# The middle stage of a fused two-layer decoder block as one program over its groups

### Which function is being tuned?

```python
x = x + _L0_attn_ref(...)            # first part
x = x + _L0_xattn_ref(...)           # second part (attention, recurrence, a dense unit)
x = x + _L0_ffn_ref(_layernorm(x), w_red, wg, W1, b1, W2, b2)
x = x + _L1_attn_ref(_layernorm(x), wq, wk, wv, wo, W1, b1, theta, theta_bias, alpha, gamma, beta)
x = x + _L1_xattn_ref(...)           # last two parts, the second stage
x = x + _L1_ffn_ref(...)

# _L0_ffn_ref, per token
gates = softmax((x @ w_red) @ wg_n.T); scores = max(gates); idx = argmax(gates)
h = gelu(x @ W1[idx] + b1[idx], approximate=False)
o = (h @ W2[idx] + b2[idx]) * scores

# _L1_attn_ref, per chunk of 64 tokens and head. In the call of this kernel x has sequences of
# 64 tokens, so each is one chunk that starts from W = W1
lr = sigmoid(xk @ theta + theta_bias); eta = token_eta * lr / 64
Z1 = xk @ W + b;  x_hat = (Z1 - mean) / std
grad_output = g * x_hat + be - (xv - xk);  gxh = grad_output * g
grad_x = (64 * gxh - sum(gxh) - x_hat * sum(gxh * x_hat)) / (64 * std)
Wn = W - (eta * xk)^T @ grad_x;  bn = b - sum(eta * grad_x)
Zq = xq @ Wn + bn
out = (xq + g * (Zq - mean2) / std2 + be) @ wo
```

### What was edited?

The eight blocks and their barriers become one block: `for g in range(-1, GROUPS + 1)` emits, on each engine, parts of group g's fast-weight layer, of group g+1's gate choice and experts, and of group g-1's output product in a fixed order. Semaphores are never cleared inside it; counts grow with the group (`at(name, k, n)`). `unit`, `sqr`, `grad`, `fw_A` and the small statistics get a second buffer, used by tile parity. Expert inputs use 2 PSUM banks (before 4), the routing rows 1 bank (before 3), the hidden buffers a ring of 2 (before 4), the head products 3 banks (before 4), and ScalarE copies out both queries and keys (before: VectorE the keys). The output product takes four tiles at once (before three and then one). The unread products and the copies `x_cur <- x_next` and `x_all <- x_cur` are gone.

```diff
-    def idle_products_tensor(b, count):
-        for n in range(count):
-            nc.tensor.matmul(bank(b), w["sel"][:, 0, :], w["fw_b_rows"][:, 0:512], start=True, stop=True)
...
+    def at(name, k, n=None):
+        return k * PER[name] + (PER[name] if n is None else n)
+    units = (unit, w["fw_b"][:, :])
+    sqrs = (sqr, w["fw_gbe"][:, :])
+    grads = (grad, w["fw_o"][:, :, :].rearrange("r p c -> r (p c)"))
+    SAs = (SA, m.sb("fw_A_2", [P, H, SEQ], m.stack_c))
+    SUM_BANK, ROW_BANK, BACK_BANK, LN4_BANK, LR_BANK, Y_BACK_BANK, Y_BANK, CHOICE_BANK = 3, 2, 2, 1, 4, 5, 6, 7
+    HEAD_BANKS = (4, 5, 6)
...
+    def y_first_tensor(pe, S, k):
+        pe.wait_ge(S["fw_unit2"], at("fw_unit2", k))
+        nc.tensor.matmul(bank(Y_BANK), w["fw_qo"][:, :], xT[:, :], start=True, stop=False).then_inc(S["y_first"], 1)
...
+    def expert_input_tensor(pe, S, k, e, c):
+        i = EC * e + c
+        if i >= 2:
+            pe.wait_ge(S["moe0_act"], at("moe0_act", k, i - 1))
...
+        nc.tensor.matmul(bank(i % 2), w["moe0_w1"][:, e, c * P:(c + 1) * P], expert_xT, start=True, stop=True)\
+            .then_inc(S["moe0_pre"], 1)
+    def expert_gelu_scalar(act, S, k, e, c):
+        act.wait_ge(S["moe0_pre"], at("moe0_pre", k, i + 1))
+        if e >= 2:
+            act.wait_ge(S["moe0_used"], at("moe0_used", k, i - 2 * EC + 1))
+        nc.scalar.activation(expert_hid[:, e % 2, c, :], bank(i % 2), ACT.Gelu, bias=w["moe0_b1"][:, e, c:c + 1])\
+            .then_inc(S["moe0_act"], 1)
+    def weight_rows_tensor(pe, S, k, e):
+        if e >= 1:
+            pe.wait_ge(S["moe0_scaled"], at("moe0_scaled", k, EC * e))
...
+        nc.tensor.matmul(bank(ROW_BANK), w["sel"][:, e, :], cwT_parts[:, :], start=True, stop=True)\
+            .then_inc(S["moe0_cw_rows"], 1)
...
+    def head_scalar(act, S, k, j):
+        act.wait_ge(S["fw_heads"], at("fw_heads", k, j + 1))
+        nc.scalar.activation((fw_qT if j % 2 == 0 else fw_kT)[:, j // 2, :], bank(HEAD_BANKS[j % 3]), ACT.Copy)\
+            .then_inc(S["fw_heads_sb"], 1)
...
+    def zq_step_tensor(pe, S, k, t):
+        pe.wait_ge(S["fw_A"], at("fw_A", k, t + 1))
+        pe.wait_ge(S["fw_step"], at("fw_step", k, t + 1))
+        for h in range(H):
+            for b in range(2):
+                rows = slice(b * SEQ, (b + 1) * SEQ)
+                mm = nc.tensor.matmul(pair[3][rows, h * TD:(h + 1) * TD], SAs[t % 2][rows, h, :],
+                                      grads[t % 2][rows, h * TD:(h + 1) * TD], start=False, ...)
+        mm.then_inc(S["fw_zq"], 1)
+    def zq_turn_tensor(pe, S, k, t):
+        pe.wait_ge(S["fw_unit2"], at("fw_unit2", k, t + 1))
...
             @block.tensor
             def _(pe):
+                for g in range(-1, GROUPS + 1):
+                    y_first_tensor(pe, S, g - 1)
+                    sum_back_tensor(pe, S, g)
+                    y_tensor(pe, S, g - 1, (0, 1, 2))
+                    y_tensor(pe, S, g - 1, (3, 4, 5))
+                    turn_of(pe, S, "ln4", g, LN4_BANK)
+                    y_tensor(pe, S, g - 1, (6, 7))
+                    rates_tensor(pe, S, g)
+                    z_tensor(pe, S, g, 0)
+                    y_back_tensor(pe, S, g - 1)
+                    hidden_turn_tensor(pe, S, g + 1)
+                    t_tensor(pe, S, g, 0)
+                    head_tensor(pe, S, g, 0)
...
+                    head_tensor(pe, S, g, 15)
+                    z_tensor(pe, S, g, 2)
+                    key_query_tensor(pe, S, g, 0)
+                    zq_tensor(pe, S, g, 0)
+                    zq_step_tensor(pe, S, g, 0)
+                    t_tensor(pe, S, g, 2)
+                    z_tensor(pe, S, g, 3)
+                    key_query_tensor(pe, S, g, 1)
+                    zq_tensor(pe, S, g, 1)
+                    zq_step_tensor(pe, S, g, 1)
+                    zq_turn_tensor(pe, S, g, 0)
+                    t_tensor(pe, S, g, 3)
+                    expert_input_tensor(pe, S, g + 1, 0, 0)
+                    key_query_tensor(pe, S, g, 2)
+                    zq_tensor(pe, S, g, 2)
+                    zq_step_tensor(pe, S, g, 2)
+                    zq_turn_tensor(pe, S, g, 1)
+                    weights_turn_tensor(pe, S, g + 1)
+                    expert_input_tensor(pe, S, g + 1, 0, 1)
+                    key_query_tensor(pe, S, g, 3)
+                    weight_rows_tensor(pe, S, g + 1, 0)
+                    biases_tensor(pe, S, g + 1)
+                    zq_tensor(pe, S, g, 3)
+                    zq_step_tensor(pe, S, g, 3)
+                    zq_turn_tensor(pe, S, g, 2)
+                    zq_turn_tensor(pe, S, g, 3)
+                    expert_input_tensor(pe, S, g + 1, 1, 0)
...
+                    expert_output_tensor(pe, S, g + 1, 7, 1)
...
         finish_phase(nc, S)
-        for g in range(GROUPS - 1):
-            middle_stage(S, g, g + 1)
-        middle_stage(S, GROUPS - 1, None)
```

More of the change, by code:

```diff
@@ new lines, in moments_of @@
+    def moments_of(dve, S, tag, k, src, ready):
+        if not real(k):
+            return
+        stats, mean_var, logvar, rs = norms[tag]
+        dve.wait_ge(S[ready], at(ready, k))
+        for t in range(GT):
+            nc.vector.bn_stats(stats[:, t, :], src[:, t, :]).then_inc(S[f"{tag}_stats"], 1)
+        for t in range(GT):
+            dve.wait_ge(S[f"{tag}_stats"], at(f"{tag}_stats", k, t + 1))
+            nc.vector.bn_aggr(mean_var[:, t, :], stats[:, t, :]).then_inc(S[f"{tag}_moments"], 1)
@@ new lines, in rstd_of, with unit_of @@
+    def rstd_of(act, S, tag, k):
+        if not real(k):
+            return
+        stats, mean_var, logvar, rs = norms[tag]
+        act.wait_ge(S[f"{tag}_moments"], at(f"{tag}_moments", k))
+        nc.scalar.activation(logvar[:, :], mean_var[:, :, 1], ACT.Ln, bias=m.eps5[:, 0:1]).then_inc(S[f"{tag}_logvar"], 1)
+        act.wait_ge(S[f"{tag}_logvar"], at(f"{tag}_logvar", k))
+        nc.scalar.activation(rs[:, :], logvar[:, :], ACT.Exp, scale=-0.5).then_inc(S[f"{tag}_rstd"], 1)
+    def unit_of(dve, S, tag, k, src, other, other_k):
+        if not real(k):
+            return
+        stats, mean_var, logvar, rs = norms[tag]
+        dve.wait_ge(S[f"{tag}_rstd"], at(f"{tag}_rstd", k))
+        if real(other_k):
+            dve.wait_ge(S[f"{other}_turned"], at(f"{other}_turned", other_k))
+        for t in range(GT):
+            nc.vector.tensor_scalar(x_norm[:, t, :], src[:, t, :], mean_var[:, t, 0:1], rs[:, t:t + 1],
+                                    ALU.subtract, ALU.mult).then_inc(S[f"{tag}_unit"], 1)
@@ new lines, in turn_of, with fast_input_scalar @@
+    def turn_of(pe, S, tag, k, b):
+        if not real(k):
+            return
+        for t in range(GT):
+            pe.wait_ge(S[f"{tag}_unit"], at(f"{tag}_unit", k, t + 1))
+            tr = nc.tensor.transpose(bank(b)[:, t * P:(t + 1) * P], x_norm[:, t, :], ident[:, :])
+        tr.then_inc(S[f"{tag}_turned"], 1)
+    def fast_input_scalar(act, S, k):
+        if not real(k):
+            return
+        act.wait_ge(S["ln4_turned"], at("ln4_turned", k))
+        if k >= 1:
+            act.wait_ge(S["y_first"], at("y_first", k - 1))
+        nc.scalar.activation(xT[:, :], bank(LN4_BANK), ACT.Copy).then_inc(S["ln4_T"], 1)
@@ L2048, in fast_tensor, with rates_tensor @@
+    def rates_tensor(pe, S, k):
+        if not real(k):
+            return
+        pe.wait_ge(S["ln4_T"], at("ln4_T", k))
+        for t in range(GT):
+            mm = nc.tensor.matmul(bank(LR_BANK)[:, t * H:(t + 1) * H], xT[:, t * P:(t + 1) * P], w["fw_lr"][:, :],
                                   start=True, stop=True)
         mm.then_inc(S["fw_lr"], 1)
[L2051 to L2143, removed]
@@ new lines, in y_first_tensor, with y_tensor @@
+    def y_first_tensor(pe, S, k):
+        if not real(k):
+            return
+        pe.wait_ge(S["fw_unit2"], at("fw_unit2", k))
+        nc.tensor.matmul(bank(Y_BANK), w["fw_qo"][:, :], xT[:, :], start=True, stop=False).then_inc(S["y_first"], 1)
+    def y_tensor(pe, S, k, pairs):
+        if not real(k):
+            return
+        pe.wait_ge(S["fw_turned_sb"], at("fw_turned_sb", k))
+        for p in pairs:
+            mm = nc.tensor.matmul(bank(Y_BANK), w["fw_go"][:, p, :], fw_qT[:, p, :], start=False, stop=(p == PAIRS - 1))
+        if pairs[-1] == PAIRS - 1:
+            mm.then_inc(S["fw_y"], 1)
@@ new lines, in hidden_turn_tensor, with hidden_added_vector @@
+    def hidden_turn_tensor(pe, S, k):
+        if not real(k):
+            return
+        pe.wait_ge(S["h_cur"], at("h_cur", k))
+        for t in range(GT):
+            tr = nc.tensor.transpose(bank(CHOICE_BANK)[:, t * P:(t + 1) * P], h_cur[:, t * P:(t + 1) * P], ident[:, :])
+        tr.then_inc(S["hid0_back"], 1)
+    def hidden_added_vector(dve, S, k):
+        if not real(k):
+            return
+        dve.wait_ge(S["hid0_back"], at("hid0_back", k))
+        if k >= 1:
+            dve.wait_ge(S["moe0_added"], at("moe0_added", k - 1))
```

(187 more changed lines are left out.)

657 lines of the change are left out of this document (443 added, 214 removed).

### What did one profiled run look like?

One profiled execution on the slowest core, in us unless ns is written; L12 is line 12 of the kernel. 1 busy time (PEld: TensorE's weight loads), 2 busy tenths in 40 slices (PEclk: granted clock), 3 DMA queues, 4 the chain that ended last, 5 costly groups with the idle time before them and its releaser, 6 DMA issues. The chain is left out here.

```text
span 2712.3 us, 39874 instructions
## 1 busy us (share of the span) xinstructions
PE 2120.3 (78%) x15433; PEld 1299.7 (48%) x15433; DVE 1639.1 (60%) x3401; ACT 1115.4 (41%) x1915; POOL 675.8 (25%) x424
## 2 busy tenths in 40 slices
PE   2587877778889949797979788887879647788887
PEld 1465555655568834544444444444444434344443
DVE  3688787887535554646463646455554557666663
ACT  2477666776444413232323332332333223434432
POOL 1467554665200010313030303121221200000000
PEclk8677788877799969898989989898989868889999
DMA  2000000000050000000000000000000000000000
GB/s 67 5 4 7 7 7 5 4 7 7 1 137 7 1 1 0 1 0 1 1 1 1 1 1 1 1 1 1 1 1 1 5 4 5 15 9 8 8 4 8
DMA packets 40539, 23.64 MB, mean 9 GB/s; under 512 B 17648, under 2 KB 36896, under 8 KB 40352
## 3 DMA queue, kind: packets, MB, share of 16 engines
q1 hardware_dynamic: 40352, 21.10, 3.0%
HBM read 18.99 MB, written 2.10 MB: 8 GB/s over the span
## 5 line engine op out<-in xcount | busy, mean ns | idle before, releaser
L2297 POOL TENSOR_TENSOR arena<-arena,fw_g 128x1024 f32<-128x1024 f32 x32 | 75.4, 2355 | 612.8 <-DVE arena L2273 612.8
L2453 DVE TENSOR_TENSOR arena<-arena,lower_banks 128x512 f32<-128x512 f32 x128 | 86.8, 683 | 94.7 <-ACT arena L2444 94.7
L2117 PE MATMUL upper_banks<-arena,fw_A 64*64 64x64 f32 x2048 | 85.7, 253 | 73.8 <-DVE arena L2264 73.8
L1881 DVE TENSOR_TENSOR arena<-arena,lower_banks 128x512 f32<-128x512 f32 x96 | 66.1, 688 | 126.0 <-ACT arena L1869 122.0
L426 ACT ACTIVATE arena<-upper_banks 128x512 f32<-128x512 f32 x192 | 107.2, 592 | 81.2 <-PE upper_banks L397 51.6
L2444 ACT ACTIVATE arena<-lower_banks,moe_b 128x512 f32<-128x512 f32 x128 | 87.8, 687 | 121.5 <-PE lower_banks L2434 119.7
L539 POOL TENSOR_TENSOR score_mha<-score_mha,row_max_mha 128x1024 f32<-128x1024 f32 x64 | 121.4, 1902 | 56.0 <-DVE row_max_mha L477 56.0
L2434 PE MATMUL lower_banks<-c_xT,moe_w 128*128 128x512 f32 x256 | 128.3, 616 | 0.0
L397 PE MATMUL upper_banks<-ident,score_mha 128*128 128x128 f32 x512 | 107.7, 357 | 24.5 <-ACT score_mha L523 14.3
L2460 PE MATMUL upper_banks<-arena,moe_w 128*128 128x512 f32 x256 | 123.9, 598 | 3.7 <-DVE arena L2453 3.7
L2117 PEld LDWEIGHTS upper_banks<-arena,fw_A 64*64 64x64 f32 x2048 | 81.0, 166 | 95.2 <-issue 95.2
(11 more groups left out here) (451 smaller groups left out, 5496.6 us busy)
## 6 DMA issues: line engine op xcount, KB each, us to landing
ctx_cur<-in_ctx_dram SPq DMA_DIRECT2D x16, 256.0 KB, 3.4
moe_w<-in_L_ffn_W_dram SPq DMA_DIRECT2D x2, 1024.0 KB
out_dram<-arena SPq DMA_DIRECT2D x8, 256.0 KB, 2.3
arena<-in_mask_Bx1x1xS_ff_dram SPq DMA_DIRECT2D x16, 64.0 KB, 2.7
arena<-in_L_xattn_lstm_w_dram SPq DMA_DIRECT2D x1, 512.0 KB, 4.8
hid_w<-in_L_xattn_ffn_w_dram SPq DMA_DIRECT2D x2, 256.0 KB, 3.0
hid_w<-in_L_xattn_w_dram SPq DMA_DIRECT2D x2, 256.0 KB
fw_q<-in_L_attn_wq_dram SPq DMA_DIRECT2D x1, 512.0 KB
```

The lines of the kernel that those rows point to most:

```text
L2117: mm = nc.tensor.matmul(pair[3][rows, h * TD:(h + 1) * TD], SA[rows, h, :], grad[rows, h * TD:(h + 1) * TD], start=False, stop=(b == 1 and ...
L2453: nc.vector.tensor_tensor(hid, hid, bank(ROW_BANK), ALU.mult).then_inc(S["moe1_scaled"], 1)
```

### How fast was the old version?

| | before |
|---|---|
| median of 3 runs | 2712.02 us |
| profiled execution, its own time | 2713.97 us |
| its span | 2712.3 us |
| PE busy (TensorE) | 2120.3 us, 78% |
| DVE busy (VectorE) | 1639.1 us, 60% |
| ACT busy (ScalarE) | 1115.4 us, 41% |
| POOL busy (GpSimd) | 675.8 us, 25% |
| granted TensorE clock, mean | 0.86 of full speed |

### Did it help?

Faster: a run takes 8.3% less time than it did.

The kernel after takes 2484.93 us, the median of 4 runs (2483.59 to 2485.88), against 2710.99 us of the kernel before beside it (2706.32 to 2712.52). The ratio is 0.9168, with a 95% interval of 0.9153 to 0.9184.

What follows compares the result with a forecast made beforehand. TensorE was taken to bound the middle stage: start 46 us, seven periods 784, last group 77 and output 10 give 917 us instead of 1160. The saving of 243 us gives 2470 us, range 2410 to 2560 us.

Steps and rivals of the forecast that it cites:

- waits and lower clock: Middle stage, each period: fixed queues, one PSUM pair for Zq and the last transposes still leave about 13 us.
- The size of the period: Middle stage, steady state: one group every 112 us after the change, against 143.0 us before.
- 98.5 us of TensorE's work at the higher clock: One group: 71.4 us for 83 products, 7 for bf16 ones, 15 for steps, key-query products and transposes, 5 for the rest.
- The uncovered start: Start of the middle stage: 46 us that nothing overlaps, choice 16 and experts 30.
- The last group and its output: End of the middle stage: a last group without experts, 77 us, and its output, 10 us.
- VectorE, near 73 us, has room: Middle stage, each period of 112 us: VectorE has about 73 us of work, so it has room.
- one PSUM pair for Zq and the last transposes: Fast-weight tiles: with fixed queues, these should still leave about 13 us of waits and lower clock per period.
- TensorE then bounds the stage: Middle stage: with waits filled and the barrier dropped, TensorE sets the period, with 98.5 us of work per group.
- The slower kernel that the forecast named: Expert part alternates, fixed orders block other engines: period 145 us, about 2760 us; chance of slower 0.04.

### Why was the prediction right, and where a term was off?

**The main cause.** The change saves 226 us because work of other tiles and other groups stands in TensorE's queue where it used to wait. A group in the steady state falls from 143.0 to 113.4 us: 14.6 us of TensorE's waits and 15.0 us of its busy time, 8.0 of them the 34 unread products; the other 7 are the higher clock (0.97 for 0.92) and the wider output product, which were not told apart. With the single program kept, but each group's parts put apart, the kernel took 2674.49 us, so the overlap of groups carries 189.6 us. With it kept and the second buffers of the tiles taken away it took 2685.07 us, so they carry 200.1 us for this order of TensorE's queue, which was left as it was. The two don't add, and each needs the other: with single buffers the next group's first expert product waited 8.8 us itself, for the PSUM pair of Z1 that VectorE gave back late.

**Half of what the overlap of groups gives is clock.** The forecast put "waits and lower clock" together. With groups apart, the same products kept TensorE busy for 117.7 us of a group instead of 104.1, at a mean granted clock of 0.87 instead of 0.97; the next group's choice, alone, ran at 0.50, the lower level (1.2 GHz), through 14 us. This 13.6 us is more than the 12.9 us of added waits. The Trainium skill, page "TensorE: Matmul & The Clock Gate", section "Why this matters for your kernels", advises against the longer idle gaps between bursts of products, because the clock drops behind them. The trace of after shows such a drop behind a wait of 2.62 us, with a granted clock of 0.57 over the next 4 us and a pair of products of 1.92 instead of 1.02 us, and none behind one of 1.25 us.

**Barriers and unread products: rightly not counted as the gain.** A barrier put back behind every turn of the loop costs 12.5 us in all. The 34 unread products per group, left out of the kernel before and nothing else changed, make it slower by 26 us (2738.06 us): the mean granted clock fell from 0.92 to 0.87, and what was left of TensorE's work took some 4.6 us longer in a group. After the change real work stands in the waits, and the clock is 0.97.

**The size of the period: right to a little over 1%.** The forecast took 98.5 us of TensorE's work at the higher clock and 13 us of waits and lower clock, 112 us. Measured were 113.4 us, 104.1 busy and 9.3 idle. A mean clock of 0.97 with two levels means at most 6% of the time at the lower one, so as an estimate 3.4 us lost to it at most: some 101 us of work where the forecast had 98.5, and some 12.7 us of waits and lower clock where it had 13. The uncovered start was forecast at 46 us and took 47.1. The last group and its output, forecast at 87 us, took 92.5, of which TensorE was idle for 12.8: without a next group its waits stand open again. All together 917 us were forecast for the stage and 933.4 measured, 16 us more (10 of them in the seven periods, 5.5 in the last group), and but for roundings that is the distance of 2484.93 us from the 2470 forecast.

**The step that failed: "VectorE, near 73 us, has room".** The forecast gave VectorE 73 us of work in a period of 112 and priced no lengthening of its operations. It is busy for 78.5 us of a group, more than the 77.5 before, although the copies of keys and of the stream have left it. It is busy for 9.6 to 9.9 of every 10 us over 40 us of heads and tiles, and TensorE's waits of 2.62 us in them and 1.25 us just behind are for it. The reason is GpSimd: most of VectorE's operations that read SBUF alone, other than reductions, stand until a GpSimd operation that began first has ended. The change brings more of them beside GpSimd: with second buffers VectorE works on one tile while GpSimd works on the other, and the next group's choice stands between the tiles. Six operations add 9.1 us to the group looked at (1.16, 1.68, 2.26, 1.87, 2.85 and 2.47 us, where they take 0.18, 0.19, 0.19, 0.16, 1.22 and 1.22 us by themselves): 3.6 us of it in two of the choice, 5.6 us in four of the tiles' own. The work itself was sized well. With single buffers, where VectorE waits for GpSimd instead, it was busy for 71.8 us of a group; the forecast's 73 left out what the overlap adds. With GpSimd's three operations per tile cut to 64 of 1024 columns the kernel took 2425.28 us, VectorE 68.6 us of a group and a group 105.7 us; what of this is collision and what is shorter chain was not separated. The forecast had put the 13 us down to fixed queues, "one PSUM pair for Zq and the last transposes". The last transposes did wait, 3.2 us, also with GpSimd cut short. The waits for the Zq pair, 3.9 us, were gone then, so VectorE's lateness makes them and not the single pair alone. The Trainium skill, page "SBUF — State Buffer", section "Who interferes with whom", says that a VectorE instruction with two SBUF inputs and a GpSimd instruction that reads SBUF exclude each other for the whole instruction, and that reductions, and those with one SBUF input outside the modes that use both port pairs, do not; by that rule the trace agrees: the subtraction of 32 elements per partition ended 0.05 us after GpSimd's operation, and a reduction of 1024 kept its 1.22 us beside another one. One of the six has a single SBUF input; the same section counts its kind among those that can enter such a mode, and it too ended 0.04 us after GpSimd's.

**"TensorE then bounds the stage": true with little to spare.** With one of each expert's two output products cut to 16 of 512 columns, which takes 5.8 us of TensorE's work out of each group, a group fell by 3.8 us and the kernel by 30.3 us, where 6.5 us and 52 were expected. Right behind TensorE stand, in the experts, VectorE's weighting with the single bank of routing rows and, in the tiles, VectorE. The slower kernel that the forecast named, in which the experts alternate and a period takes 145 us, did not come. Its 2760 us were also added up wrongly: with the forecast's own start of 46 us, seven periods of 145, and 87 us for the end, the kernel takes 2700 us, so even that period would not have made it slower than before.

### What carries over to other kernels?

Where one engine waits inside every turn of a loop, look for work of the next turn that is free at that point, and count two gains: the wait, and the clock of the products behind it. Filling needs a place in the queue and a buffer both; with the parts of a group put apart, or with single buffers, the kernel was only 27 to 38 us faster than before. Before moving VectorE operations into a full stretch, look at what GpSimd runs there: an operation of 0.2 us may take two.

### What was not expected of the hardware?

- VectorE's stall behind GpSimd is no idle time in the profile. It is in the operation's own duration, 2.26 us for 128x32 elements; a spread of one line's durations (0.19 to 2.27 us) shows it, the view of waits doesn't. It goes both ways: GpSimd's product with the row statistics takes 1.90 us where it began first, and 2.94 us where a VectorE operation of 1.22 us with two SBUF inputs had begun 0.04 us earlier.
- Products that nobody reads were worth 26 us in the kernel before: without them the mean granted clock was 0.87 instead of 0.92.
